# Window attention and spectral filter over eight images: the forward transform folded about its middle, tokens moved in seven strips, and the ends of attention reordered

## The chip, the cores and the metric

One core of a Trainium2 chip runs the whole kernel in one launch. The metric is the device time of an execution in microseconds (us); the value of a kernel is the median over its runs.

## What is computed

The input x is 8 images of 128 channels and 56 x 56 tokens in float32. The reference, cut to what matters:

```python
x = x + conv(_ln_c(x))             # norm over channels, window attention
t = _to_tokens(x)                  # (8, 3136, 128)
t = t + ffn(_ln_t(t))              # norm over channels, spectral filter
# conv: q, k, v = proj(x); 7 x 7 windows of 64 tokens each
logit = q_win @ k_win.T;  r_idx = top_k(logit, 4)
o = softmax(q_h @ k_sel.T * SCALE) @ v_sel          # 8 heads of 16, 4 windows of keys
out = (o + depthwise3x3(v)) @ W_o + b_o
# ffn: causal convolution of the tokens with 16 filters over 3136 tokens by
# rfft / irfft of padded length, mixed by M_phi_plus, M_phi_minus and M_u
```

The Fourier transform is done by matrix products in two levels. Token t = 32 n + r, with n in 0..97 and r in 0..31; the first level transforms over n, for each r and each channel, into 99 frequencies of a circle of 196 points. Phase and sum over r ("join") come in a later stage.

## The kernel before, in words

`attention_and_dft` handles the images one after the other, `filter_and_product` and `inverse_and_store` follow, and neither is changed. Channels lie on the 128 partitions, tokens along the row. An image's tokens are seven strips of 448 (`image(v, k)`), a strip is seven windows of 64. Each engine runs its own list (`whole_image` in each block), written out by hand and tied by semaphores, so the order of the work is the order of the code.

For each image `b` the order is:

1. Queries, keys and values. TensorE projects strip k (L486, L487, L495) and turns the values' strip into token rows (`tokens`, L423). ScalarE writes queries (L618) and values (L623, L624), VectorE writes keys `kT` (L769) and spreads the token rows (`spread_tokens`, L763). Window means give the four chosen windows.
2. Attention, 49 windows. GpSimd gathers keys (`gather`, L346) and copies values (`copy_values`, L358), TensorE makes scores (`scores`, L432, four row tiles of 32), transposes (L444) and products (`values`, L460); VectorE takes maxima (`maxima`, L688), reciprocals (L705) and normalises (L709), and adds the taps of the 3 x 3 convolution between (`positional`, L698, L701). ScalarE does the exponentials (L595) and copies the transposed probabilities (L604). GpSimd adds both parts (`add_positional`, L368).
3. `project` (L471) and `residual` (L713) strip by strip, and woven in, the second norm, `norm_step(b, 1, k)`: centre (L399), square and copy (L580, L581), variance (L405), deviation (L587), reciprocal (L678), spread (L414), scale (L673) into `xn`.
4. The forward transform. TensorE transposes 32 slices of `xn` with a step of 32 tokens (L527) into eight pieces, copied to `utok` by VectorE (L801) and ScalarE (L636) in turn. Then 16 matmuls (L538): `dft[:, c, :]` of 98 x 99, cosines for c = 0 and sines for c = 1, against 512 columns of `utok`. Two banks alternate, and VectorE (L807) and ScalarE (L649) empty one each. Woven in, from the fifth on, is the next image's first norm, `norm_step(b + 1, 0, k)`, with the window sums (L681). SyncE stores four quarters of the spectrum (L320).

SyncE also stores the image's tokens (L313) when all strips are done, and then loads the next image (L267), each as one transfer. The instructions that feed the window sums into the projections (L478, L479) open step 1 of the next image. Of the later stages the texts use one line only: L945 and L946, where GpSimd lays out the filters.

The transform before, in its own lines:

```python
src = xn[:, t0:t0 + RF * (NA - 1) + 1:RF]
last = nc.tensor.transpose(ps[0:NA, 4 + t % 4, r * C:(r + 1) * C], src, ident[:])
nc.tensor.matmul(ps[0:NFA, q % 2, :], dft[:, c, :], utok[:, 4 * grp:4 * grp + 4, :],
                 start=True, stop=True).then_inc(dft_ready, 1)
```

## Time and profile before

| what | us |
|---|---|
| median of 3 runs | 3281.91 |
| lowest, highest | 3273.21, 3283.76 |
| profiled execution, its own time | 3280.25 |
| its span | 3278.4 |
| busy: TensorE matmul, weight load | 3038.6, 2326.7 |
| busy: VectorE, ScalarE, GpSimd | 2250.3, 2018.6, 853.7 |

The span runs from the first to the last instruction of one profiled execution; the execution's own time also holds what lies around it. A busy figure is an average over stages with different limits. The attention stage fills the first 1886 us.
### The profile page before, as it was taken

The numbers are of one execution on the slowest core, as the hardware profiler recorded it, in microseconds if no ns is written. First come the engines' busy times: TensorE is split into PE (matmuls) and PEld (weight loads), VectorE is DVE, ScalarE is ACT, GpSimd is POOL, SyncE is SP. The second block draws the span as 40 slices with busy tenths as digits, with TensorE's granted clock in tenths as the row PEclk, the third lists the DMA queues.
The fourth block names the chain that finished last, engine by engine and source line by source line (L and its number), as shares of the span: only waits on it lengthen the run. The fifth ranks groups of instructions, "written<-read, shape, count | busy, mean of one in ns | idle before, by whom it ended". The sixth has DMA issues, their size and how long they took to land. (4 is left out here: it accounts for less than half of the span.)

```text
span 3278.4 us, 149972 instructions
## 1 busy us (share of the span) xinstructions
PE 3038.6 (93%) x63612; PEld 2326.7 (71%) x63612; DVE 2250.3 (69%) x4158; ACT 2018.6 (62%) x4288; POOL 853.7 (26%) x2721
## 2 busy tenths in 40 slices
PE   6999999989989989989899857999999999999898
PEld 3765756746747747657657514888888888888798
DVE  4877867867868868768778648666666666666344
ACT  5866867858858758768668547555555555555210
POOL 3632623604505405315225200111111111111000
PEclk9999999999999999999999977999999999999899
DMA  1221221221222122122212272232323323232698
GB/s 39 49 67 59 49 76 50 49 80 46 48 81 45 41 84 48 38 87 49 65 59 49 65 122 62 71 87 86 87 83 88 88 84 90 85 87 82 153 253 256
DMA packets 210051, 261.44 MB, mean 80 GB/s; under 512 B 28617, under 2 KB 187797, under 8 KB 201051
## 3 DMA queue, kind: packets, MB, share of 16 engines
q1 hardware_dynamic: 209371, 251.71, 28.6%
q8 instruction: 508, 8.32, 1.1%
q14 instruction: 172, 1.41, 0.2%
HBM read 122.17 MB, written 78.08 MB: 61 GB/s over the span
## 5 line engine op out<-in xcount | busy, mean ns | idle before, releaser
L1351 DVE COPY gf<-psb 128x512 f32<-128x512 f32 x800 | 515.6, 686 | 321.9 <-PE psb L1183 313.2
L595 ACT ACTIVATE shared<-ps,nmax 128x256 f32<-128x256 f32 x1568 | 616.0, 476 | 191.8 <-DVE nmax L688 190.4
L1290 ACT ACTIVATE gf<-psb 128x512 f32<-128x512 f32 x800 | 435.6, 595 | 441.1 <-PE psb L1183 440.9
L688 DVE TENSOR_REDUCE nmax<-ps 128x2 f32<-128x512 f32 x784 | 505.4, 686 | 174.7 <-PE ps L432 173.6
L346 POOL COPY ksel<-kT 128x64 f32 x1568 | 321.9, 247 | 621.3 <-DVE kT L769 585.2
L1183 PEld LDWEIGHTS psb<-vcur,ms 114*128 114x128 bf16 x12800 | 400.6, 98 | 80.7 <-issue 77.9
L1183 PE MATMUL psb<-vcur,ms 114*128 114x64 bf16 x12800 | 444.9, 193 | 9.4 <-issue 8.3
L444 PE MATMUL ps<-ident,shared 128*128 128x128 f32 x3136 | 440.2, 284 | 8.8 <-ACT probT L604 5.7
L444 PEld LDWEIGHTS ps<-ident,shared 128*128 128x128 f32 x3136 | 344.7, 143 | 145.6 <-issue 136.5
L604 ACT ACTIVATE probT<-ps 128x512 f32<-128x512 f32 x784 | 431.8, 619 | 3.0 <-PE ps L444 3.0
L358 POOL COPY vsel<-vtok 64x256 f32 x784 | 320.3, 434 | 434.9 <-PE ps L460 429.7
L1191 PE MATMUL psb<-gf,ux 128*32 128x128 f32 x12672 | 429.7, 276 | 0.4 <-issue 0.4
L432 PE MATMUL ps<-ksel,shared 32*128 32x256 f32 x3136 | 369.4, 437 | 27.9 <-DVE vtok L763 15.9
L1191 PEld LDWEIGHTS psb<-gf,ux 128*32 128x32 f32 x12672 | 322.5, 109 | 25.3 <-issue 1.4
L701 DVE SCALAR_TENSOR_TENSOR xn<-vpad,lw,xn 128x448 f32<-128x448 f32 x448 | 283.5, 633 | 4.0
L460 PE MATMUL ps<-probT,vsel 128*32 128x64 f32 x12544 | 261.9, 222 | 3.1 <-issue 2.6
L460 PE MATMUL ps<-probT,spar 128*32 128x64 f32 x12544 | 256.3, 219 | 3.5 <-issue 2.6
L432 PEld LDWEIGHTS ps<-ksel,shared 32*128 32x128 f32 x3136 | 201.2, 188 | 74.4 <-issue 20.8
L460 PEld LDWEIGHTS ps<-probT,vsel 128*32 128x32 f32 x12544 | 196.4, 109 | 69.6 <-issue 68.4
L1138 POOL COPY ux<-ux 128x512 f32<-128x512 f32 x50 | 30.8, 616 | 814.6 <-DVE ux L1335 814.6
L705 DVE RECIPROCAL rinv<-ps 128x64 f32<-128x64 f32 x392 | 215.1, 549 | 15.3 <-PE ps L460 15.0
L460 PEld LDWEIGHTS ps<-probT,spar 128*32 128x32 f32 x12544 | 209.9, 110 | 6.8 <-issue 6.0
(132 smaller groups left out, 3633.8 us busy)
## 6 DMA issues: line engine op xcount, KB each, us to landing
vsel<-vtok SPq DMA_DIRECT2D x784, 64.0 KB, 2.0
spectrum_scratch<-shared SPq DMA_DIRECT2D x32, 792.0 KB
product_scratch<-zst SPq DMA_DIRECT2D x99, 256.0 KB, 3.3
xin<-spectrum_scratch SPq DMA_DIRECT2D x49, 512.0 KB, 5.4
mix<-const_part_join_dram SPq DMA_DIRECT2D x49, 512.0 KB, 4.8
yin<-product_scratch SPq DMA_DIRECT2D x48, 384.0 KB
xs<-in_x_dram SPq DMA_DIRECT2D x8, 1568.0 KB, 6.7
x_scratch<-xs SPq DMA_DIRECT2D x8, 1568.0 KB, 5.2
```

The costliest lines, as they stand in the source:

```text
L346: last = nc.gpsimd.tensor_copy(ksel[:, u, j * WT:(j + 1) * WT], kT[:, bass.ds(n * WT, WT)])
L358: last = nc.gpsimd.tensor_copy(vsel[0:WT, u, j // 2].rearrange("p e c -> p (e c)"), vtok[:, bass.ds(routed[j], 1)].rearrange("p a e c -> p ...
L432: nc.tensor.matmul(ps[:, hp, 0:TOPK * WT], qz[rows, w].rearrange("p s t -> p (s t)"), ksel[rows, w % NBUF, :], start=True, stop=True).then ...
L444: last = nc.tensor.transpose(ps[:, 4 + a, (2 * h + kt) * C:(2 * h + kt + 1) * C], prob[:, w % 2, 2 * a + h, kt * C:(kt + 1) * C], ident[:])
L460: last = nc.tensor.matmul(ps[rows, 6 + w % 2, total * WT:(total + 1) * WT], spar[:, eo, :] if total else vsel[:, u, kt, eo, rows], probT[: ...
L595: nc.scalar.activation(prob[:, w % 2, hp, :], ps[:, hp, 0:TOPK * WT], ACT.Exp, bias=nmax[:, w % 2, hp:hp + 1]).then_inc(exp_done, 1)
L604: nc.scalar.activation(probT[:, w % 2, 2 * a:2 * a + 2].rearrange("p a b c -> p (a b c)"), ps[:, 4 + a, :], ACT.Copy).then_inc(t_evac1 if ...
L688: nc.vector.tensor_reduce(nmax[:, w % 2, 2 * a:2 * a + 2], ps[:, 2 * a:2 * a + 2, 0:TOPK * WT], AX.X, ALU.max, negate=True).then_inc(max_d ...
L1183: last = nc.tensor.matmul(ps[:, 2 + blk % 4, 64 * e:64 * e + 64], ms[:, odd, 8 * blk + e, :], vcur[:, z, odd, :], start=True, stop=True)
L1191: last = nc.tensor.matmul(ps[32 * g:32 * g + 32, 6 + f, i * C:(i + 1) * C], turned(z, f, jl, 2 * odd + c), gf[:, odd, f * 2 * JL + 2 * jl ...
L1290: nc.scalar.activation(dst, src, ACT.Copy).then_inc(g_evac1, 1)
L1351: nc.vector.tensor_copy(dst, src).then_inc(g_evac0, 1)
```

## The change

The first level of the transform is folded: cos is even and sin is odd about the middle of its circle of 196 points, and for n and 98 - n the factors of an even frequency are equal (cosine) or opposite (sine), those of an odd one the reverse. So the sums s(n) = x(n) + x(98 - n) and differences d(n) = x(n) - x(98 - n), n = 1..48, carry everything, and one matrix of 50 rows serves the sums (with n = 0 and 49) and one of 49 rows the differences (with n = 0). Sums lie in rows 0 to 49 of `utok`, differences in rows 64 to 112, in the two row halves of TensorE. VectorE makes the sums, GpSimd the differences (four instructions each, eight r at a time), ScalarE copies the two ends. The result lies in the memory of the keys (`kspace`), is transposed from there, and ScalarE alone copies the eight transposed pieces. For odd frequencies the two results stand for each other's parts, and the table `join` of the later stage is reordered to match.

The next image's first two strips of the first norm begin inside the end of the second norm. Tokens are stored and loaded strip by strip. The first projection stands ahead of the last window's product; keys are projected a strip ahead; the first scores and their maxima stand ahead of the last spread of tokens.

```diff
+FOLD = 64 + NA // 2
+    fold = np.zeros((FOLD, NFA), np.float32)
+    fold[0:50, 0::2], fold[0:50, 1::2] = np.cos(ang)[0:50, 0::2], -np.sin(ang)[0:50, 1::2]
+    fold[64:FOLD, 1::2], fold[64:FOLD, 0::2] = np.cos(ang)[0:49, 1::2], -np.sin(ang)[0:49, 0::2]
+    wf[:, :, :, 1::2] = wf[:, ::-1, :, 1::2].copy()
...
+        kspace = sb("kspace", [C, RF * FOLD])
+        kT = kspace[:, 0:T]
+        folded = kspace[:].rearrange("p (r n) -> p r n", n=FOLD)
+        strided = xn[:].rearrange("p (n r) -> p n r", r=RF)
...
# SyncE
-                    sp.wait_ge(x2_ready, 7 * b + 7)
-                    sp.dma_start(x2_d[bass.ds(b, 1)].rearrange("a c t -> (a c) t"), xs[:]).then_inc(x2_stored, 16)
-                    if not final:
-                        load_image(b + 1)
+                    for k in range(NW + 1):
+                        if k < NW:
+                            store_strip(b, k)
+                        if k and not final:
+                            load_strip(b + 1, k - 1)
...
# GpSimd
+                nc.gpsimd.memset(kspace[:, T:], 0.0).then_inc(fold_ends, 2)
...
+                    pool.wait_ge(normed, 14 * b + 14 + FREE)
+                    for g in range(4):
+                        rows = slice(8 * g, 8 * g + 8)
+                        nc.gpsimd.tensor_tensor(folded[:, rows, 65:FOLD].rearrange("p r n -> p n r"), strided[:, 1:49, rows],
+                                                strided[:, 97:49:-1, rows], ALU.subtract).then_inc(fold_diff, 1)
...
# TensorE
-                    pe.wait_ge(vt_done, 28 * b + 28)
-                    pe.wait_ge(v_done, 7 * b + 7)
                     for k in range(NWIN + 2):
                         if k < NWIN:
                             scores(b, k)
+                        if k == 0:
+                            pe.wait_ge(vt_done, 28 * b + 28)
+                            pe.wait_ge(v_done, 7 * b + 7)
+                        if k == NWIN + 1:
+                            project(b, 0)
...
-                    pe.wait_ge(o_evac, NWIN * b + NWIN + 2)
-                    project(b, 0)
-                    for k in range(NW + 2):
+                    for k in range(NW):
                         if k + 1 < NW:
                             project(b, k + 1)
                         norm_step(b, 1, k)
+                    if not final:
+                        centre_strip(b + 1, 0, 0)
+                    variance(b, 1, NW - 1)
+                    spread(b, 1, NW - 2)
+                    if not final:
+                        centre_strip(b + 1, 0, 1)
+                        variance(b + 1, 0, 0)
+                    spread(b, 1, NW - 1)
...
+                    for t in range(8):
+                        if t % 2 == 0:
+                            pe.wait_ge(fold_sum, 4 * b + t // 2 + 1)
+                            pe.wait_ge(fold_diff, 4 * b + t // 2 + 1)
+                        if t >= 4:
+                            pe.wait_ge(ut_evac, 8 * b + t - 3)
+                        for r in range(4):
+                            last = nc.tensor.transpose(ps[0:FOLD, 4 + t % 4, r * C:(r + 1) * C], folded[:, 4 * t + r, :], ident[:])
+                        last.then_inc(tr_ready, 1)
+                    for grp in range(NGROUP):
+                        pe.wait_ge(ut_evac, 8 * b + grp + 1)
+                        if grp:
+                            pe.wait_ge(u_evac0, 8 * b + grp + FREE)
+                            pe.wait_ge(u_evac1, 8 * b + grp + FREE)
+                        for z, rows in enumerate((slice(0, 50), slice(64, FOLD))):
+                            nc.tensor.matmul(ps[0:NFA, z, :], dft[rows, :], utok[rows, 4 * grp:4 * grp + 4, :],
+                                             start=True, stop=True).then_inc(dft_ready, 1)
...
# ScalarE
+                    for t in range(8):
                         act.wait_ge(tr_ready, 8 * b + t + 1)
+                        nc.scalar.activation(utok[:, 4 * t:4 * t + 4, :].rearrange("p a b -> p (a b)"), ps[0:FOLD, 4 + t % 4, :], ACT.Copy).then_inc(ut_evac, 1)
...
# VectorE
+                    maxima(b, 0)
                     spread_tokens(b, NW - 1)
...
+                    for g in range(4):
+                        rows = slice(8 * g, 8 * g + 8)
+                        nc.vector.tensor_tensor(folded[:, rows, 1:49].rearrange("p r n -> p n r"), strided[:, 1:49, rows],
+                                                strided[:, 97:49:-1, rows], ALU.add).then_inc(fold_sum, 1)
```

How the rows move. TensorE, from the end of the second norm into the transform; before (L414 spread, L527 transposes, L538 transform, L399 centre, L405 variance):

```order
L399 MATMUL ps<-xs,centre_mat 128x448
L405 MATMUL ps<-sq,qmean 32x112 x4
L414 MATMUL ps<-rstd,qspread 128x112 x4
L405 MATMUL ps<-sq,qmean 32x112 x4
L414 MATMUL ps<-rstd,qspread 128x112 x8
L527 MATMUL ps<-ident,xn 98x128 x32
L538 MATMUL ps<-shared,dft 99x512 x5
L399 MATMUL ps<-xs,centre_mat 128x448
L538 MATMUL ps<-shared,dft 99x512
L399 MATMUL ps<-xs,centre_mat 128x448
L405 MATMUL ps<-sq,qmean 32x112 x4
L538 MATMUL ps<-shared,dft 99x512
```

The same place now (L428 centre, L436 variance, L448 spread, L582 transposes, L590 transform):

```order
L428 MATMUL ps<-xs,centre_mat 128x448
L436 MATMUL ps<-sq,qmean 32x112 x4
L448 MATMUL ps<-rstd,qspread 128x112 x4
L582 MATMUL ps<-ident,kspace 113x128 x32
L590 MATMUL ps<-shared,dft 99x512 x4
L428 MATMUL ps<-xs,centre_mat 128x448
L436 MATMUL ps<-sq,qmean 32x112 x4
L448 MATMUL ps<-rstd,qspread 128x112 x4
L590 MATMUL ps<-shared,dft 99x512 x2
L428 MATMUL ps<-xs,centre_mat 128x448
L436 MATMUL ps<-sq,qmean 32x112 x4
L448 MATMUL ps<-rstd,qspread 128x112 x4
```

Two strips of the next norm stand ahead of the transposes, and each pair of transform matmuls is followed by a step of the norm, where before one matmul was, with five ahead of the first step and three behind the last.

VectorE, from the end of the first step into attention; before (L763 token rows, L769 keys, L688 maxima, L698 and L701 taps):

```order
L769 TENSOR_SCALAR kT<-ps,bk 128x448
L763 COPY vtok<-ps 64x4x4x16 x2
L763 COPY vtok<-ps 64x3x4x16 x2
L763 COPY vtok<-ps 64x4x4x16 x2
L763 COPY vtok<-ps 64x3x4x16 x2
L688 TENSOR_REDUCE nmax<-ps 128x2 x2
L698 TENSOR_SCALAR xn<-vpad,lw,lb 128x448
L701 SCALAR_TENSOR_TENSOR xn<-vpad,lw,xn 128x448
L688 TENSOR_REDUCE nmax<-ps 128x2 x2
```

and now (L851 token rows, L857 keys, L776 maxima, L786 and L789 taps):

```order
L857 TENSOR_SCALAR kspace<-ps,bk 128x448
L851 COPY vtok<-ps 64x4x4x16 x2
L851 COPY vtok<-ps 64x3x4x16 x2
L851 COPY vtok<-ps 64x4x4x16 x2
L851 COPY vtok<-ps 64x3x4x16 x2
L776 TENSOR_REDUCE nmax<-ps 128x2 x2
L851 COPY vtok<-ps 64x4x4x16 x2
L851 COPY vtok<-ps 64x3x4x16 x2
L786 TENSOR_SCALAR xn<-vpad,lw,lb 128x448
L789 SCALAR_TENSOR_TENSOR xn<-vpad,lw,xn 128x448
L776 TENSOR_REDUCE nmax<-ps 128x2 x2
```

The last keys stand one spread of tokens earlier, and the first window's maxima stand ahead of the last spread.

## Rows read from the trace of the kernel before

**Rows 1.** SyncE's timeline; stretch: length, busy PE, PEld, DVE, ACT, POOL, granted clock, DMA.
```profile
462.75 0.36 SPq L313 DMA_DIRECT2D x_scratch<-xs  x1
695.38 0.35 SPq L313 DMA_DIRECT2D x_scratch<-xs  x1
...
470.10:504.70 34.60, 32.10 (x191) 15.21 (x191) 21.03 (x33) 15.63 (x33) 0.00 (x0) 0.95 0.33 118
```
**Rows 2.** Timeline of TensorE, end of attention.
```profile
446.79 1.77 PE L471 MATMUL ps<-oT,wo 128*128 128x448 f32 x4 [0.91 <-DVE oT L709]
```
**Rows 3.** Timeline of TensorE, transposes, transform and the next image's first projection.
```profile
470.10 5.39 PE L527 MATMUL ps<-ident,xn 128*98 128x128 f32 x32 [0.74 <-DVE xn L673]
...
494.35 1.10 PE L538 MATMUL ps<-shared,dft 98*99 98x512 f32 x2
495.29 0.92 PE L399 MATMUL ps<-xs,centre_mat 128*128 128x448 f32 x2
...
496.89 1.10 PE L538 MATMUL ps<-shared,dft 98*99 98x512 f32 x2
...
504.66 0.39 PE L478 MATMUL ps<-xsum,wqkv 128*128 128x49 f32 x2 [0.89 <-ACT shared L649]
```
**Rows 4.** Timeline of VectorE, one step of the woven norm.
```profile
496.27 0.68 DVE L807 COPY shared<-ps 99x512 f32<-99x512 f32 x1
497.02 0.62 DVE L673 TENSOR_TENSOR xn<-xc,ps 128x448 f32<-128x448 f32 x1
497.56 0.85 DVE L678 RECIPROCAL rstd<-std 128x112 f32<-128x112 f32 x1
498.32 0.56 DVE L681 TENSOR_REDUCE xsum<-xn 128x7 f32<-128x448 f32 x1
```
**Rows 5.** Timeline of TensorE inside attention: four score matmuls, eight transposes.
```profile
596.72 0.71 PE L432 MATMUL ps<-ksel,shared 32*128 32x256 f32 x8
597.36 1.09 PE L444 MATMUL ps<-ident,shared 128*128 128x128 f32 x8
```
**Rows 6.** Lines L701, L358 and L368: duration ns least/median/most.
```profile
L701 DVE SCALAR_TENSOR_TENSOR xn<-vpad,lw,xn x448: 585/589/855, 68.9 to 1835.2; 128x448 f32<-128x448 f32 x150
...
L358 POOL COPY vsel<-vtok x784: 392/396/882, 66.4 to 1829.8; 64x256 f32 x196
...
L368 POOL TENSOR_TENSOR oT<-oT,xn x56: 1122/1131/1139, 97.3 to 1840.1; 128x448 f32<-128x448 f32 x56
```
**Rows 7.** Groups by line: a GpSimd copy in runs of three, a ScalarE copy, a table load.
```profile
L946 POOL COPY phix<-deltas 98x96 f32<-98x96 f32 x1 | 0.7, 742 | 0.0
...
L636 ACT ACTIVATE shared<-ps 98x512 f32<-98x512 f32 x32 | 19.1, 598 | 58.0 <-PE ps L527 58.0
...
L643 ACT ACT_TABLE_LOAD x1 | 1.3, 1283 | 0.0
```
**Rows 8.** Timelines of TensorE, VectorE and GpSimd, last tokens to the first transposes of attention.
```profile
524.56 0.63 PE L423 MATMUL ps<-ident,vwin 128*128 128x128 f32 x4 [0.38 <-ACT vwin L623]
527.18 0.71 PE L432 MATMUL ps<-ksel,shared 32*128 32x256 f32 x8 [1.99 <-DVE vtok L763]
529.27 2.22 PE L432 MATMUL ps<-ksel,shared 32*128 32x256 f32 x8 [1.38 <-ACT shared L595]
531.42 1.97 PE L444 MATMUL ps<-ident,shared 128*128 128x128 f32 x8
...
530.79 1.42 DVE L688 TENSOR_REDUCE nmax<-ps 128x2 f32<-128x512 f32 x2 [0.30 <-PE ps L432]
...
524.32 2.42 POOL L346 COPY ksel<-kT 128x64 f32 x12 [76.11 <-DVE kT L769]
```
**Rows 9.** Table of stretches: thin stretches, where the column after GpSimd's is the granted clock.
```profile
470.00:473.00 3.00, 2.90 (x14) 2.77 (x15) 0.80 (x3) 0.60 (x1) 0.00 (x0) 0.53 0.61 151
...
531.00:534.00 3.00, 3.00 (x19) 2.09 (x16) 1.79 (x3) 2.48 (x6) 2.61 (x9) 0.50 0.35 76
```
**Rows 10.** Groups by line: a clearing of a buffer by GpSimd.
```profile
L332 POOL MEMSET vpad<- 128x3364 f32 x1 | 2.9, 2902 | 0.3 <-POOLq L1528 0.3
```

More of the change, by code:

```diff
@@ new lines, in spread @@
+                def spread(b, which, k):
+                    n = 14 * b + 7 * which + k
+                    if which and k == 0:
+                        pe.wait_ge(o_evac, NWIN * b + NWIN + 2)
+                    pe.wait_ge(inverted, n + 1)
+                    pe.wait_ge(normed, n + FREE)
+                    for j in range(4):
+                        rows = slice(32 * j, 32 * j + 32)
+                        last = nc.tensor.matmul(ps[:, 4 + j, 0:QT], qspread[rows, :], rstd[rows, n % 2, :], start=True, stop=True)
+                    last.then_inc(spread_ready, 1)
@@ L417, in tokens @@
+                    if 1 <= k <= NW:
+                        variance(b, which, k - 1)
+                    if k >= 2:
+                        spread(b, which, k - 2)
                 def tokens(b, k):
```

284 lines of the change are left out of this document (156 added, 128 removed).

## The prediction

> **What bounds the kernel now.** I read the timeline of SyncE's queue first: the same store of a finished image is issued at 462.75 and at 695.38, so one of the eight images takes 232.6 us [rows 1]. Of these 152 lie between the first scores at 527.18 [rows 8] and the next image's first projection (446.79 + 232.6) [rows 2]: the 49 windows of attention, which the change leaves alone; so are the filters, the products and the inverse transform. What it touches are three seams of an image, and there the timelines of TensorE and VectorE and the table of stretches count.
>
> Seam one, the end of attention: TensorE sits idle for 0.91 us, until VectorE has normalised the last window, before it may project [rows 2]. Seam two, from the last normalised strip of the second norm (TensorE's transposes start at 470.10) to the next image's projections (504.66), is 34.6 us, in which TensorE is busy for 32.1 [rows 1, 3]: 32 transposes, then 16 transform matmuls with the next image's first norm woven between. TensorE bounds this stretch, so halving the transform's matmuls should count, and VectorE, with 21.0 us busy, is the next limit. Seam three, the start of attention: after the last token transposes (524.56) TensorE waits 1.99 us for VectorE to spread tokens, then for the first exponentials [rows 8].
>
> **The change, part by part.**
>
> *End of attention.* The first projection goes ahead of the last window's product, and its residual ahead of that window's reciprocal. TensorE's work is the same and fills the gap of 0.91 us [rows 2]; everything behind it (centre, square, the table load) moves along. The strip's sum of attention and positional part is long done, so the new place adds no wait. VectorE's residual sits ahead of the last reciprocal, while TensorE still runs that window's product. Gain 0.9 us times 8 = 7.2; ends 0.5 and 1.2.
>
> *Second norm.* Two strips of the next image now start inside the tail of the second norm, where TensorE was waiting anyway. I cost this at nothing (ends -0.5 and +0.8 us an image): one reciprocal of 0.85 us [rows 4] now stands on VectorE between the last normalised strip and the first sum, but GpSimd's first difference, which is longer, runs beside it and covers it.
>
> *Loads and stores in seven pieces.* SyncE issues 14 transfers for 2. One issue is 0.36 us [rows 1], so at most 5.0 us of issuing, spread over the second norm, and behind it in the queue stand only the spectrum stores, due later. The next image's first strip is wanted only at the end of the second norm, which lasts 23.3 us (446.79 to 470.10) [rows 2, 3]. Cost nothing; were that cover gone, each late strip would cost a transfer's latency.
>
> *The fold.* New work: VectorE makes four sums and GpSimd four differences, of 384 elements each, all from xn. No row has this shape. The nearest on VectorE is the positional tap with two operands from the buffer, 448 elements, 0.585 us at the least [rows 6]; with 384 I take 0.5. The nearest on GpSimd is the addition of 448 elements, 1.131 us [rows 6], whose ratio of 2.52 ns an element gives 0.97. From above I bound GpSimd by the copy of 96 elements in runs of three, 0.742 us, 7.7 ns an element [rows 7]: 2.97 us each. From below I take half of the addition's rate, as for a one-source copy. I take 0.97, because that row has the same operation and runs of eight.
> Do the two engines run beside each other? The rows say no. A tap that mostly takes 0.589 reaches 0.855, and GpSimd's copy that mostly takes 0.396 reaches 0.882 [rows 6]: the excess of 0.49 is about a tap's length. Each blocks the other for about an instruction. So a pair is 0.97 + 0.5, with hand-over 1.54 us, and four pairs end 6.3 us after the last normalised strip (with 0.15 to start); side by side it would be 4.3. The Trainium skill, page "SBUF — State Buffer", section "Who interferes with whom", says that a VectorE instruction with two SBUF inputs and a GpSimd instruction that reads SBUF exclude each other for a whole instruction. The trace agrees with that, by the 0.882 beside 0.396; it speaks against this change. Another rule speaks against it too: the Trainium skill, page "GPSIMD Engine Reference", section "Performance pitfalls for Q7 kernels", puts 50% on reads stepping over 8 bytes. The subtraction's steps of 452 bytes are on the write side, and no run here shows their price; were writes to pay the same, my estimate would be 3241 us.
>
> *Transposes.* 32 as before, in four batches of eight behind the four pairs. A batch of eight takes 1.09 us at the full clock [rows 5] and 1.97 at the lower [rows 8]; the last one ends at 6.3 + 1.1 = 7.4. ScalarE copies all eight pieces, 0.598 each [rows 7], two in 1.2 us beside a pair of 1.54: it keeps up.
>
> *Transform.* 16 matmuls at full height, one in 0.94 us (494.35 to 495.29) [rows 3], become 16 of half height, in pairs on separate halves of the rows. Is a pair one or two long? Four score matmuls of 32 rows and 256 columns, on separate quarters, take 0.64 us (596.72 to 597.36) [rows 5]; one after the other at 0.94 for 512 columns they would be 1.9. So row tiles do run together, with about 0.2 us for a weight load that nothing hides. For a pair I take 1.06; ends 0.94 and 1.88.
> A group is then 1.06 and the norm's centre, variance and spread, 0.85 + 0.33 + 0.42 = 1.60 (495.29 to 496.89) [rows 3]: 2.66. VectorE in the same step: copy 0.75, scale 0.54, reciprocal 0.76, sum 0.5 (496.27 to 498.8) = 2.55 [rows 4], now in every step and not in every other. The two nearly balance; I take 2.75. The sequence from the last normalised strip: 7.4; first pair 1.06; its copies 0.7, since the next pair needs both freed banks; six groups 16.5; last pair 1.06; last spread, scale and sum 1.65. Sum 28.4 against 34.6.
> TensorE idles about 2 us before the first batch and stays thin until the last. Even now the granted clock is 0.53 in 470 to 473 and 0.50 in 531 to 534 [rows 9], the lower level of 1.2 GHz, both behind thin stretches. I take 0.7 us more for batches at 1.97 (ends 0 and 2.5). That gives 29.1: gain 5.5 us, times the 7 transitions = 38.5.
>
> *Start of attention.* Keys are projected one strip ahead, so the last keys are written 2.7 us earlier and GpSimd gathers before 524.32 [rows 8]; ScalarE's first strip in turn begins 0.8 later, which I expect to leave 0.5 at the end. The first scores follow the token transposes at about 525.7 instead of 527.18, and the first maxima run before the last spread of tokens, which now ends near 528.6. Second scores 528.6 for 529.27, transposes 529.4 for 531.42, but the second maxima only about 0.9 earlier [rows 8]. The gain lies between 0.9 and 2.2; I take 1.6, times 8 = 12.8.
>
> *Once.* The last image has no norm to hide the copies: a pair and its copies are 1.06 + 0.75, eight of these 14.5 us, as long as the sixteen matmuls (15.0), but the fold is added, and ScalarE's table load of 1.283 [rows 7] now holds up the second pair, and VectorE's weights hold up others: I take 3.5 (ends 0 and 6). GpSimd's clearing of 480 columns, by a row of 2.902 for 3364 [rows 10], puts 0.4 ahead of the start.
>
> Sum: -7.2 - 38.5 - 12.8 + 3.5 + 0.4 = -54.6. The profiled execution took 3280.25 us, its span 3278.4, the median of the three runs 3281.91, so the sum stands within 2 us of the median. Forecast **3225 us** (3280.25 - 54.6 = 3225.65).
>
> **Rivals.**
> *The fold is cheap* (no exclusion that matters, clock kept): 2.0 + 0.7 less in 7 images and 2.0 in the last, 21 us in all, 3204. For it: the contended copies are few; against it: both engines here read the same tile back to back. 0.13.
> *The row halves don't overlap.* A pair is 1.88, eight of them 0.82 more in each image, 52 us in all: 3278, no change. For it: a wide matmul is two instructions, and the second half queues behind both of the first; against it: the score row has the same form. 0.12.
> *GpSimd's subtraction becomes the bound, and the kernel is slower.* Place: its four instructions ahead of the four batches. Its writes are single elements with wide gaps. Write at 7.7 ns (the copy's row) plus 2.52 for the reads makes 10.2 ns an element, 3.9 us each, 11.8 more in each of 8 images: 3225 + 94 = 3319. It decides from 54.6 / 8 / 4 = 1.7 us over 0.97 on, about 2.7 each. Against it: the runs of eight in the reads, and that the 96-element copy has runs of three. 0.08.
> *GpSimd at 1.5 to 1.7 us*, between: some 0.6 more, four times, in 8 images, 19 us: 3244. 0.09.
>
> **How the numbers follow.** The forecast has 0.58, with its own range of 3207 to 3242 from the ends above. The range 3198 to 3262 takes in the cheap fold and the slower GpSimd, and leaves out 0.12 + 0.08. A measurement of this kernel tells about 0.3% (10 us) from no change. Faster: 0.58 + 0.13 + 0.09 and 0.03 of the halves' rival (partial overlap) = 0.83; same: 0.08, the rest of it and a piece of the last; slower 0.09.
>
> **What would show it.** A period of about 224.5 us by the stores of one strip. Each difference near 1.0 us and alternating with the sums; if the sums last 0.5 and the differences 1.0 and both overlap, the exclusion was wrong. Pairs near 1.06 from the first half to the centre matmul; 1.9 means no overlap. Groups 2.75 apart: longer with VectorE saturated means that its copy in every step is the bound. The gap before the first projection gone; second scores 3.5 us or so behind the token transposes. The forecast fails if differences pass 1.7 us or if pairs run one half after the other.

## The result, and the profile after

The changed kernel takes 3261.15 us, the median of six runs (3256.55 to 3265.71), where the kernel before took 3282.29 beside it (3273.21 to 3283.76). The ratio is 0.9936, with a 95% interval of 0.9921 to 0.9951: 21 us faster (16 to 26 by the interval), where the prediction had 55. Its profiled execution took 3260.28 us, with a span of 3258.5 (20 under the 3278.4 of before), and its mean granted clock was 0.955 of 2.4 GHz, against 0.967 before. The kernel does less work and TensorE does it at a lower clock.

SyncE's timeline gives the length of an image, by the store of the first strip:

```profile
445.44 2.32 SPq L286 DMA_DIRECT2D x_scratch<-xs  x2
...
673.94 2.33 SPq L286 DMA_DIRECT2D x_scratch<-xs  x2
```

673.94 - 445.44 = 228.5 us, where it was 232.6 [rows 1] and 224.5 had been forecast. What follows goes through the changed kernel seam by seam: the end of the second image, and from 499.00 us on the start of the third.

TensorE at the end of attention. The last window's product (L502) now has the first projection (L513) ahead of it, and the gap of 0.91 us [rows 2] is gone:

```profile
443.67 1.02 PE L513 MATMUL ps<-oT,wo 128*128 128x448 f32 x2
444.62 0.65 PE L502 MATMUL ps<-probT,vsel 128*32 128x64 f32 x32
...
446.50 0.92 PE L428 MATMUL ps<-xs,centre_mat 128*128 128x448 f32 x2
```

The fold, first by source line with the duration in ns as least, median and most over all 32 instructions, for VectorE's sums:

```profile
L899 DVE TENSOR_TENSOR kspace<-xn x32: 816/1568/1599, 242.4 to 1844.7; 128x384 f32<-128x384 f32 x32
```

and GpSimd's differences:

```profile
L409 POOL TENSOR_TENSOR kspace<-xn x32: 996/1455/1468, 241.9 to 1845.5; 128x384 f32<-128x384 f32 x32
```

VectorE's timeline at the same place:

```profile
467.84 0.62 DVE L750 TENSOR_TENSOR xn<-xc,ps 128x448 f32<-128x448 f32 x1 [1.01 <-PE ps L448]
468.38 0.85 DVE L757 RECIPROCAL rstd<-std 128x112 f32<-128x112 f32 x1
469.14 5.42 DVE L899 TENSOR_TENSOR kspace<-xn 128x384 f32<-128x384 f32 x4
```

An undisturbed sum lasts 0.82 and an undisturbed difference 1.00; most show 1.57 and 1.46, since each waits for the other engine. The last sum ends at 469.14 + 5.42 = 474.56, which is 6.1 us after the last normalised strip (468.46). The forecast had 6.3.

TensorE from the transposes to the next image's projections:

```profile
470.40 6.62 PE L582 MATMUL ps<-ident,kspace 128*113 128x128 f32 x32 [2.63 <-DVE kspace L899]
476.96 1.10 PE L590 MATMUL ps<-shared,dft 50*99 50x512 f32 x4
479.05 1.10 PE L590 MATMUL ps<-shared,dft 50*99 50x512 f32 x4 [0.99 <-DVE shared L907]
480.09 1.02 PE L428 MATMUL ps<-xs,centre_mat 128*128 128x448 f32 x2
...
481.78 0.68 PE L590 MATMUL ps<-shared,dft 50*99 50x512 f32 x2
```

```profile
495.41 1.10 PE L590 MATMUL ps<-shared,dft 50*99 50x512 f32 x4 [0.63 <-DVE shared L907]
496.65 0.49 PE L448 MATMUL ps<-rstd,qspread 32*128 32x112 f32 x8
499.00 0.39 PE L520 MATMUL ps<-xsum,wqkv 128*128 128x49 f32 x2 [1.85 <-DVE xsum L761]
...
500.27 1.70 PE L533 MATMUL ps<-xn,wqkv 128*128 128x448 f32 x2
501.77 1.70 PE L525 MATMUL ps<-xn,wqkv 128*128 128x448 f32 x2
```

A pair of half-height matmuls takes 1.04 us (479.05 to 480.09; forecast 1.06), and groups stand 2.73 apart (479.05 to 481.78; forecast 2.75; first to last pair of the seven, 479.05 to 495.41, six groups, 16.36). So the transform went as forecast. But look at the last two rows. A projection of 448 columns, 0.91 to 0.92 at the full clock, now takes 1.70. The table of stretches has the granted clock in the column after GpSimd's:

```profile
470.00:473.00 3.00, 2.60 (x12) 2.63 (x13) 3.00 (x4) 1.14 (x2) 3.00 (x3) 0.50 0.01 3
...
495.00:500.00 5.00, 2.60 (x18) 1.45 (x19) 3.81 (x7) 0.95 (x3) 0.00 (x0) 1.00 0.43 156
500.00:502.00 2.00, 2.00 (x5) 0.99 (x4) 0.68 (x1) 0.14 (x1) 0.00 (x0) 0.56 0.57 219
502.00:504.00 2.00, 2.00 (x5) 0.62 (x5) 0.49 (x1) 1.34 (x2) 0.00 (x0) 0.58 0.00 0
525.00:528.00 3.00, 2.99 (x16) 2.08 (x16) 2.77 (x5) 0.97 (x3) 2.74 (x9) 0.50 0.12 27
```

The same table in the kernel before, for the five microseconds that end one microsecond into the projections:

```profile
500.66:505.66 5.00, 4.11 (x20) 1.78 (x17) 2.65 (x5) 1.54 (x4) 0.00 (x0) 1.00 0.33 128
```

Before, the tail of the transform kept TensorE busy for 4.11 us of these 5.00, and the projections ran at 1.00. In the changed kernel the tail is thin, 2.60 of 5.00 with an idle stretch of 1.85 at its end, and the clock drops to 1.2 GHz just as the projections start. They are the densest stretch of the seam, and TensorE bounds them. The Trainium skill, page "TensorE: Matmul & The Clock Gate", section "Why this matters for your kernels", asks that there be no long idle gaps of TensorE between bursts of matmuls, because its clock then goes back to the lower level. The trace agrees that it drops, by 0.56 behind the thin tail and 1.00 behind the full one, and no gap in this tail is longer than 1.85 us.

TensorE at the start of attention, after the last token transposes:

```profile
521.02 0.63 PE L465 MATMUL ps<-ident,vwin 128*128 128x128 f32 x4 [0.86 <-DVE vtok L851]
521.58 0.71 PE L474 MATMUL ps<-ksel,shared 32*128 32x256 f32 x8
525.01 1.24 PE L474 MATMUL ps<-ksel,shared 32*128 32x256 f32 x8 [2.72 <-DVE vtok L851]
526.18 1.97 PE L486 MATMUL ps<-ident,shared 128*128 128x128 f32 x8
```

From the last sums (499.00) to the last token transposes it is 22.02 us, where it was 524.56 - 504.66 = 19.90 [rows 3, 8]. The first scores come straight behind, as meant, but the second ones 3.99 us after the tokens, where they came 4.71 after them, and the transposes 5.16 after, where it was 6.86 (forecast 4.0 and 4.8). What follows is slower: the clock is 0.50 from 525 on, and the first products come 10.67 us after the tokens, where it was 11.20.

And the last image, where no norm lies between the groups:

```profile
1852.69 1.10 PE L590 MATMUL ps<-shared,dft 50*99 50x512 f32 x4 [2.30 <-ACT shared L727]
...
1859.61 2.03 PE L590 MATMUL ps<-shared,dft 50*99 50x512 f32 x4 [0.85 <-DVE shared L907]
1862.49 2.03 PE L590 MATMUL ps<-shared,dft 50*99 50x512 f32 x4 [0.85 <-DVE shared L907]
```

A group is 2.88 us instead of the 1.81 of the prediction, since a pair takes 2.03 at the lower clock.

**The ledger.** I read the same landmarks off TensorE's and VectorE's timelines in all eight images of both profiled executions and added up each stretch:

| stretch, us over all images | before | after | difference | forecast |
|---|---|---|---|---|
| start, until the first sums (L478, now L520) | 40.8 | 43.0 | +2.2 | +0.4 |
| last sums to last token transposes | 162.1 | 180.7 | +18.5 | 0 |
| to the first products of attention | 90.7 | 85.4 | -5.3 | -12.8 with the next row |
| to the last transposes of attention | 1102.1 | 1107.3 | +5.2 | |
| to the first centre matmul | 50.4 | 39.3 | -11.1 | -7.2 |
| to the last normalised strip | 172.6 | 175.4 | +2.8 | 0 |
| to the next image's sums (7 times) | 244.3 | 210.0 | -34.3 | -38.5 |
| last image, to the copied spectrum | 22.7 | 29.9 | +7.2 | +3.5 |
| everything later | | | -5.2 | 0 |
| sum | | | -20.0 | -54.6 |

The row of 1102 varies by up to 3.7 us between images of one execution, so I read nothing from its 5.2 alone. The expectation of end_alone below has 38.8 and -11.6 for the row after it; the rows themselves come to 39.3 and -11.1.

### The profile page after: what moved, and what is told of

The parts are those of the page before. It is cut to its first block and busy times, and to the rows that moved or that the text cites. A ratio compares the mean times of both kernels' runs of the same rounds, so it can differ in the third digit from the quotient of the medians.

```text
span 3258.5 us, 150488 instructions
## 1 busy us (share of the span) xinstructions
PE 3017.4 (93%) x63612; PEld 2324.6 (71%) x63612; DVE 2266.4 (70%) x4158; ACT 2034.8 (62%) x4336; POOL 893.1 (27%) x2754
## 5 line engine op out<-in xcount | busy, mean ns | idle before, releaser
L776 DVE TENSOR_REDUCE nmax<-ps 128x2 f32<-128x512 f32 x784 | 504.2, 684 | 179.6 <-PE ps L474 178.8
L368 POOL COPY ksel<-kspace 128x64 f32 x1568 | 316.6, 243 | 388.7 <-DVE kspace L857 360.1
L789 DVE SCALAR_TENSOR_TENSOR xn<-vpad,lw,xn 128x448 f32<-128x448 f32 x448 | 284.8, 636 | 4.0
L502 PE MATMUL ps<-probT,vsel 128*32 128x64 f32 x12544 | 264.0, 224 | 1.1 <-issue 0.8
L502 PE MATMUL ps<-probT,spar 128*32 128x64 f32 x12544 | 257.3, 221 | 1.9 <-issue 1.4
L502 PEld LDWEIGHTS ps<-probT,vsel 128*32 128x32 f32 x12544 | 198.1, 111 | 73.8 <-issue 72.8
L502 PEld LDWEIGHTS ps<-probT,spar 128*32 128x32 f32 x12544 | 211.7, 111 | 4.1 <-issue 3.7
```

Source lines behind the costliest of these rows:

```text
L368: last = nc.gpsimd.tensor_copy(ksel[:, u, j * WT:(j + 1) * WT], kT[:, bass.ds(n * WT, WT)])
L502: last = nc.tensor.matmul(ps[rows, 6 + w % 2, total * WT:(total + 1) * WT], spar[:, eo, :] if total else vsel[:, u, kt, eo, rows], probT[: ...
L776: nc.vector.tensor_reduce(nmax[:, w % 2, 2 * a:2 * a + 2], ps[:, 2 * a:2 * a + 2, 0:TOPK * WT], AX.X, ALU.max, negate=True).then_inc(max_d ...
```

## The experiments

The theory after the result: the fold itself earns what it was forecast to, and a lower clock takes some 20 us of it back, in the projections, in the last image and in the start of attention, where the clock was already low before the change. Rivals: the reordered start of attention costs something by itself; the fold's contention between VectorE and GpSimd is what's missing. Each run of a variant is compared with runs of the kernel before on the same chip; a difference in us is the ratio's distance from 1, times the median of before there.

**start_as_before.** The changed kernel with the start of attention in its old order.

```diff
-                    keys(0)
                     for k in range(NW):
...
-                        if k + 1 < NW:
-                            keys(k + 1)
+                        keys(k)
...
+                    pe.wait_ge(vt_done, 28 * b + 28)
+                    pe.wait_ge(v_done, 7 * b + 7)
                     for k in range(NWIN + 2):
...
-                    maxima(b, 0)
```

> The changed kernel with the start of attention put back: keys projected behind the queries, no scores ahead of the last spread of tokens, maxima in their old place. Theory (the clock took the gain): the reorder gained nothing net in the changed kernel, so this one takes the same time within 4 us (about 3258 to 3266 us); from the last token transposes to the last window it is as long as with the reorder, and the projections are 0.5 us an image shorter, since ScalarE is no longer late. Rival (the reorder pays 1.6 us an image as forecast, and something else ate the gain): 12 us slower than the changed kernel, about 3274 us.

3254.93 us (3249.71 to 3259.17), ratio 0.991 (0.9894 to 0.9927). Undoing the reorder makes the changed kernel no slower. The median is 6 us lower, but the intervals of the two ratios overlap, so a gain isn't shown. From the last sums to the last tokens it is 21.5 us in five of the eight images and 23.0 in three.

**warm_tail.** Two matmuls into a free bank behind the last spread of the woven norm, where TensorE is idle.

```diff
+                def filler(count, bank, lo, hi):
+                    for _ in range(count):
+                        nc.tensor.matmul(ps[:, bank, lo:hi], ident[:], wqkv[:, 0:hi - lo], start=True, stop=True)
...
+                    if not final:
+                        filler(2, 3, QT, QT + 384)
```

> The changed kernel with two extra matmuls of 384 columns on TensorE behind the last spread of the next image's norm, whose results nobody reads. Theory (TensorE's thin tail at the end of the transform lets its clock fall to 1.2 GHz in the next projections): granted clock 1.00 in the projections, from the window sums to the last token transposes 20.4 us for 22.4, so 7 times 1.6 to 2.0 us = 11 to 14 us less than the changed kernel, about 3248 us. Rival (the projections are longer because keys go first and ScalarE starts late): no change, 3261 us, or some us more for the extra work.

3239.05 us (3232.99 to 3241.17), ratio 0.9863 (0.9844 to 0.9881): 22 us under the changed kernel for two matmuls more. TensorE's timeline:

```profile
493.93 0.49 PE L452 MATMUL ps<-rstd,qspread 32*128 32x112 f32 x8
494.35 1.56 PE L422 MATMUL ps<-wqkv,ident 128*128 128x384 f32 x4
496.28 0.39 PE L524 MATMUL ps<-xsum,wqkv 128*128 128x49 f32 x2 [0.37 <-DVE xsum L767]
...
497.55 0.92 PE L537 MATMUL ps<-xn,wqkv 128*128 128x448 f32 x2
```

and its table of stretches:

```profile
497.40:502.00 4.60, 4.60 (x14) 2.17 (x13) 2.03 (x7) 2.94 (x6) 0.00 (x0) 1.00 0.25 91
```

The added matmuls (L422) fill the hole, the clock stays at 1.00, the projection is back at 0.92, and the stretch from sums to tokens is 20.38 us in each of images 2 to 8. Over all images it is 165.2, against 180.7: 15.5 of the 22.

**warm_tail_small.** The same two instructions with 16 columns in place of 384, as a control.

```diff
-                        filler(2, 3, QT, QT + 384)
+                        filler(2, 3, QT, QT + 16)
```

> Control for warm_tail: the same two added matmuls at the same place behind the last spread of an image, but of 16 columns in place of 384, so that the instruction stream is the same and TensorE is hardly occupied by them. Theory 1 (warm_tail's 22 us came from TensorE being occupied, which kept the clock at 2.4 GHz through the next projections): no gain over the changed kernel, 3256 to 3266 us, the granted clock of the projections 0.5 to 0.6 at their start again. Rival (two more instructions there change which work comes first, and the clock is an accompaniment): about 3239 us as warm_tail.

3256.83 us (3255.89 to 3257.53), ratio 0.9941 (0.9919 to 0.9964). The gain is gone, and the clock of the projections is low again:

```profile
501.00:503.00 2.00, 2.00 (x4) 0.97 (x4) 0.68 (x1) 0.12 (x2) 0.00 (x0) 0.55 0.54 209
```

Over all images the stretch from sums to tokens is 177.5 us, against 165.2 with 384 columns. So it was TensorE's occupation and not the instructions' presence. With this the cause of the largest loss is shown.

**fold_vector.** All eight instructions of the fold on VectorE.

```diff
-                        nc.gpsimd.tensor_tensor(folded[:, rows, 65:FOLD].rearrange("p r n -> p n r"), strided[:, 1:49, rows],
...
+                        nc.vector.tensor_tensor(folded[:, rows, 65:FOLD].rearrange("p r n -> p n r"), strided[:, 1:49, rows],
...
```

> The changed kernel with VectorE making the differences as well as the sums, GpSimd none. Theory (the two engines exclude each other, so a pair costs 1.0 + 0.46 us): eight instructions of VectorE at about 0.46 each end some 1.7 us earlier than the four pairs. If the fold's end sets the transposes' end, 1.7 us an image less, 14 us in all, 3247 us. Rival (TensorE at 1.2 GHz, 2.0 us for a batch of eight transposes, sets it): only the first batch starts some 0.3 us earlier, 2 to 4 us in all, 3258 us. If there were no exclusion, VectorE alone would be later than both side by side.

3263.88 us (3261.96 to 3272.61), ratio 0.9948 (0.993 to 0.9966): no different from the changed kernel. VectorE's timeline:

```profile
471.98 0.74 DVE L893 TENSOR_TENSOR kspace<-xn 128x384 f32<-128x384 f32 x1
472.57 0.80 DVE L895 TENSOR_TENSOR kspace<-xn 128x384 f32<-128x384 f32 x1
473.22 0.80 DVE L893 TENSOR_TENSOR kspace<-xn 128x384 f32<-128x384 f32 x1
```

Undisturbed, they follow each other at about 0.66 us, more than I had taken, and eight of them end 6.0 us after the last normalised strip, against 6.1. The exclusion is real, but sharing the fold between two engines gains nothing over one.

**warm_all.** warm_tail, and the same matmuls at the other thin places: three ahead of the transposes, one after the first pair, one after each pair of the last image, four between the first and the second scores.

```diff
                         if k == 0:
+                            filler(4, 6, 0, 384)
...
+                    filler(3, 1, 0, 384)
                     pe.wait_ge(fold_ends, 2 * b + 4)
...
+                        if grp == 0 or final:
+                            filler(1, 3, QT, QT + 384)
```

> The changed kernel with extra matmuls of 384 columns, whose results nobody reads, wherever TensorE waits: two behind the last spread, three ahead of the transposes, one behind the first pair and one behind each pair of the last image, four between the first and the second scores. Theory (the clock is what took the gains): beyond the 11 to 14 us of the tail, batches of transposes at full clock save about 1 us an image, the first windows of attention 2 us an image, the last image 5 us: together 35 to 40 us less than the changed kernel, about 3223 us. Rival (the waits themselves, not the clock, set these stretches): no more than the tail's gain, or slower by the fillers where they delay work, 3250 us or more.

3221.44 us (3216.83 to 3232.23), ratio 0.9823 (0.9801 to 0.9846): 58 us under the kernel before and, by the medians, 40 under the changed one. The first products of attention come 9.12 us after the tokens instead of 10.67 (9.33 at most), and the first transform pair 5.29 us after the first transposes instead of 5.26 to 6.65.

**before_new_start.** The kernel before with the reordered start of attention alone.

```diff
+                    keys(0)
                     for k in range(NW):
...
+                        if k + 1 < NW:
+                            keys(k + 1)
...
+                    maxima(b, 0)
```

> The kernel before with the reordered start of attention alone: the next strip's keys ahead of a strip's queries, the first window's scores and maxima ahead of the last tokens' copies. No fold. The prediction gave this term -1.6 us an image, -12.8 us: 3270 us. The ledger of the two traces shows nothing for it (from the first values on, the stretch of attention came out as before), and start_as_before was not slower than the changed kernel. Theory 1 (worth nothing on the path): within 4 us of the kernel before of this call. Rival (the prediction's term holds where the projections are at full clock, and only the change's fold took it away): 10 to 14 us faster.

3279.55 us (3268.6 to 3285.41, 12 runs) beside 3278.38 of 17 runs, ratio 1.0006 (0.9993 to 1.0019): nothing, against the -12.8 of the prediction. TensorE's timeline:

```profile
528.13 0.63 PE L423 MATMUL ps<-ident,vwin 128*128 128x128 f32 x4 [0.86 <-DVE vtok L770]
528.69 0.71 PE L432 MATMUL ps<-ksel,shared 32*128 32x256 f32 x8
532.12 1.24 PE L432 MATMUL ps<-ksel,shared 32*128 32x256 f32 x8 [2.72 <-DVE vtok L770]
533.29 1.97 PE L444 MATMUL ps<-ident,shared 128*128 128x128 f32 x8
```

The order moved as meant: here too the transposes come 5.16 us after the tokens. But ScalarE's later first strip costs 0.48 us in the projections (20.38 for 19.90), the early scores leave a gap of 2.72 behind them, and in six of eight images the first products come 10.68 us after the tokens, where they came 11.07 to 11.79 before.

**before_warm_start.** The kernel before with added matmuls and nothing else: three ahead of the first scores, two behind them.

```diff
                     pe.wait_ge(q_done, 14 * b + 14)
+                    filler(3, 6, 0, 384)
                     pe.wait_ge(vt_done, 28 * b + 28)
...
+                        if k == 0:
+                            filler(2, 6, 0, 384)
```

> The kernel before with three matmuls of 384 columns put ahead of the first window's scores, while TensorE waits for the last copies of tokens, and two more between the first and the second scores. Nothing is left out; they only add. In the kernel before the clock is granted at 1.2 GHz about where attention begins (0.50 in 531:534, rows 9), and after these waits TensorE is the engine that the first transposes wait for. Theory 1 (the clock is set by how thinly TensorE is occupied just before, and the low clock has a price there of 1.5 to 2 us an image): granted clock near 1.00 from the first scores on, the kernel 12 to 16 us faster than before, 3266 to 3273 us. Rival A (the start of attention is set by VectorE's maxima and GpSimd's differences, whatever TensorE's clock): within 4 us of before. Rival B (the added matmuls stand in front of the scores and only delay them): 8 x 0.8 = 6 us slower.

3260.36 us (3250.52 to 3264.59), ratio 0.9945 (0.9925 to 0.9965): 18 us faster, about as much as the whole change. TensorE's timeline:

```profile
524.88 2.10 PE L394 MATMUL ps<-wqkv,ident 128*128 128x384 f32 x6
526.99 0.71 PE L436 MATMUL ps<-ksel,shared 32*128 32x256 f32 x8
527.63 1.56 PE L394 MATMUL ps<-wqkv,ident 128*128 128x384 f32 x4
529.12 1.69 PE L436 MATMUL ps<-ksel,shared 32*128 32x256 f32 x8
530.73 1.10 PE L448 MATMUL ps<-ident,shared 128*128 128x128 f32 x8
```

The transposes take 1.10 instead of 1.97 [rows 8], the clock in 531:534 is 1.00 instead of 0.50 [rows 9], and the first products come 9.83 us after the tokens in every image: 78.6 in all, against 90.7. That is 12.1 of the 18 us. So the low clock made the stretch that I had meant to shorten by a new order 1.5 us longer in each image.

**warm_all_start_as_before.** warm_all with the old order of the start; three matmuls ahead of the first scores and two behind.

```diff
-                    keys(0)
...
+                    filler(3, 6, 0, 384)
+                    pe.wait_ge(vt_done, 28 * b + 28)
+                    pe.wait_ge(v_done, 7 * b + 7)
...
-                            filler(4, 6, 0, 384)
+                            filler(2, 6, 0, 384)
```

> The kernel with all the added matmuls (warm_all, 3221.4 us), with the order of the start of attention as in the kernel before: queries ahead of keys, the first scores behind the last copies of tokens, no early maxima; three added matmuls stand ahead of the first scores and two behind them. From the last sums to the first values warm_all took 20.38 + 9.12 = 29.5 us in each of images 1 to 7. Theory 1 (the reorder of the start is worth nothing on the path, and its gain was lost to the clock only in part): 28.5 to 30.5 us for the same stretch, the time within 5 us of warm_all, 3216 to 3226. Rival (the reorder is worth its 1.6 us an image once the clock is full, as the prediction had it; the low clock hid it): 31 us or more for that stretch, and the time 12 us above warm_all, about 3234.

3214.73 us (3214.51 to 3232.27), ratio 0.9822 (0.98 to 0.9844), the same as warm_all within the intervals. From sums to first products it is mostly 19.90 + 9.83 = 29.73, against mostly 29.50 in warm_all. At the full clock the new order is worth 0.2 us an image up to that point, and nothing that shows in the time.

**end_alone.** The kernel before with the reordered end of attention alone.

```diff
+                        if k == NWIN + 1:
+                            project(b, 0)
...
-                    pe.wait_ge(o_evac, NWIN * b + NWIN + 2)
-                    project(b, 0)
...
+                        if k == NWIN + 2:
+                            residual(b, 0)
```

> The kernel before with the reordered end of attention alone: the first projection ahead of the last window's product, its residual ahead of that window's reciprocal. The prediction gave this term -0.9 us an image, -7.2 us: 3272 us or so beside 3279. The ledger of the two traces gives more: from the last transposes of probabilities to the first centre matmul, summed over the eight images, 50.4 us in the kernel before and 38.8 in the changed one, -11.6. Theory 1 (the end of attention pays what the ledger shows): 7 to 12 us faster, that stretch near 4.9 us in each image. Rival (what is gained there only lets TensorE idle longer elsewhere): within 3 us of before.

3272.45 us (3265.27 to 3275.67), ratio 0.9956 (0.9939 to 0.9972): 14 us faster, 9 to 20 by the interval. In its profiled execution the stretch itself comes to 42.4 us, against 50.4, and to 4.9 in four of the eight images. That is 8.0 us; where the rest of the 14 comes from isn't shown.

**fold_alone.** The changed kernel with both ends of attention as before.

```diff
-                    keys(0)
...
-                        if k == NWIN + 1:
-                            project(b, 0)
...
+                    pe.wait_ge(o_evac, NWIN * b + NWIN + 2)
+                    project(b, 0)
...
-                    maxima(b, 0)
```

> The changed kernel with both ends of attention as in the kernel before, so that the fold, the copies by ScalarE, the strips in seven pieces and the next image's first norm started earlier are all that is left of the change. The prediction gave these -38.5 + 3.5 + 0.4 = -34.6 us. By the ledger the seam itself gained 34.3 us, and 12 to 16 of them were lost again in the next image's projections, whose clock fell, 7 in the last image and 2 at the start. Theory 1: 10 to 16 us faster than before, 3263 to 3269, with projections of 21.5 us instead of 19.90 in most images. Rival (the loss in the projections belongs to the reordered start and not to the fold): 25 us or more faster, projections at 19.90.

3265.46 us (3262.14 to 3266.18), ratio 0.9935 (0.992 to 0.995): 21 us faster (16 to 26), between the theory's 10 to 16 and the rival's 25, so the time fits neither. The projections tell the two apart: 21.5 or 21.6 us in five of images 2 to 8 and 22.9 in two, against 19.90. They add up to 176.5, 14 more than before, with no reordered start in this kernel. So most of that loss belongs to the fold.

**before_warm_both.** before_warm_start with three more matmuls ahead of the transposes.

```diff
+                    filler(3, 1, 0, 384)
                     pe.wait_ge(normed, 14 * b + 14 + FREE)
```

> before_warm_start with three more matmuls of 384 columns ahead of the 32 transposes of the kernel before (bank 1), which then find TensorE at 1.2 GHz (0.53 in 470:473, rows 9). Nothing is left out. This is the kernel before with the clock kept at both of its thin places, to be set beside warm_all_start_as_before, which is the same with the fold and the end of attention: the difference is what these two are worth at the full clock. Theory 1: the transposes take about 4.5 us instead of 6.5 and the seam, from the last normalised strip to the next projections, some 33 us: 6 to 10 us faster than before_warm_start (which was 18 under before), ratio to before about 0.992, and the fold with the end of attention is then worth about 35 us or more. Rival (the transposes are held by their copies and not by the clock, and the matmuls put ahead delay them): within 3 us of before_warm_start.

3273.84 us (3266.52 to 3279.71), ratio 0.9966 (0.9953 to 0.9978). My theory missed here: it is 7 us slower than before_warm_start by the ratios, where I had 6 to 10 faster. The intervals of the two ratios overlap a little, but the traces show the loss in its place: from the last normalised strip to the next sums, with the last image, 274.8 us against 267.2. TensorE's timeline:

```profile
469.01 3.78 PE L394 MATMUL ps<-wqkv,ident 128*128 128x384 f32 x6
472.62 3.66 PE L535 MATMUL ps<-ident,xn 128*98 128x128 f32 x32
```

and VectorE's:

```profile
469.12 0.62 DVE L681 TENSOR_TENSOR xn<-xc,ps 128x448 f32<-128x448 f32 x1 [0.67 <-PE ps L418]
```

The transposes are quicker, 3.66 for 5.39 [rows 3], but their strip was ready at 469.74, and they wait until 472.62 behind three matmuls that themselves ran at the low clock. Added matmuls pay only where TensorE is idle anyway for as long as they last. In warm_all the same three stand in the 6 us of the fold, where nothing waits for TensorE.

## Why the prediction was wrong, by its steps

*The step that failed* is the price of a thin TensorE. The prediction saw the low clock behind both thin stretches of the kernel before [rows 9], and it saw that the fold leaves TensorE thin around its batches of transposes ("until the last"). It put the whole price of the clock at 0.7 us an image, on the transposes. It did not ask what runs just behind the new thin tail. That is the next image's projections, and they cost 18.5 us. Of these warm_tail gave back 15.5; the other 3 are about what the reordered start costs there by itself (165.9 in before_new_start against 162.1). The same omission is in the last image (+7.2 for +3.5), whose pairs run at 2.03; in warm_all, where the clock stays up there, its row is 23.9 and not 29.9.

*Start of attention, -12.8.* Missed altogether, and the second step that failed: before_new_start measures +2 (-2 to +6). The instants of the prediction nearly came out (second scores 4.0 us after the tokens, transposes 5.2 for 4.8). What failed is that the prediction took earlier transposes for time gained. Three pairs of profiled executions differ in this order (the pair of warm_all also in how many matmuls are added at the start). In us over the eight images, new order and old:

| | sums to tokens | to the first products | to the last transposes | together |
|---|---|---|---|---|
| before_new_start, before | 165.9, 162.1 | 82.6, 90.7 | 1105.2, 1102.1 | 1353.7, 1354.9 |
| changed kernel, start_as_before | 180.7, 176.8 | 85.4, 91.9 | 1107.3, 1099.4 | 1373.4, 1368.1 |
| warm_all, warm_all_start_as_before | 166.0, 161.7 | 73.3, 78.6 | 1101.8, 1098.8 | 1341.1, 1339.1 |

Each time the projections take some 4 us more, the way on to the first products 5 to 8 us less, and the 49 windows 3 to 8 us more. All six executions with the new order have 1101.5 to 1107.8 us in the windows, the seven with the old one 1098.8 to 1102.5. What is gained ahead of the first products is gone by the end of the windows, at the full clock too, so it isn't the clock that the reorder failed by. What lengthens the windows is open. The clock has a price of its own there, which the prediction left out: added matmuls gained 18 us in the kernel before, the new order nothing.

*End of attention, -7.2.* Right in mechanism, too small: the ledger has -11.1, end_alone 9 to 20 in time and 8.0 in the stretch itself. The gap of 0.91 was the typical image; in two images the stretch was 7.4 and 7.9 us and not 5.8.

*The fold.* Right: the two engines exclude each other, a pair costs what one stretched difference lasts, 1.46 (forecast 1.54), and it ends 6.1 us after the last strip (6.3). The Trainium skill, page "SBUF — State Buffer", section "Who interferes with whom", says that a VectorE instruction with two SBUF inputs contends with a GpSimd instruction that reads SBUF, and that the ports which they share are an exclusive lock. The trace agrees, by 0.82 and 1.00 undisturbed beside 1.57 and 1.46. fold_vector shows that this didn't matter, since VectorE alone needs as long. The prediction's two sizes were 0.5 and 0.97; a sum is in truth 0.66 from start to start.

*Transform.* Right: pair 1.04, group 2.73, and the halves overlap. The seam came to 30.54 in the image shown where I had 29.1. The 1.4 more are the batches at the lower clock (first pair at 8.5 us for 8.1), the second pair 2.09 behind the first for 1.76, and from the last pair to the next sums 3.59 for 2.71. Over seven images it is -34.3 for -38.5.

*Second norm and strips, 0.* Small: +2.8 in the ledger, inside the ends given.

*Rivals.* The halves do overlap, and GpSimd's difference alone lasts 1.00 and never 1.7, so neither of these came. The time between came by a road that none of the rivals described. The 3261 us lie just inside the range of 3198 to 3262, whose upper part was drawn for a slower GpSimd; that it holds the measurement is luck.

With the clock kept, the fold and the end of attention are worth 58 - 18 = 40 us (warm_all_start_as_before less before_warm_start); the terms forecast for them, with those of the last image and the start, sum to -41.8. That comparison is between two runs' ratios, each with some 7 us of interval, and the added matmuls of the tail, of the last image and ahead of the transposes stand on one side only.

What stays open: why the 49 windows are longer with the new order, the -5.2 in the later stages, which no run isolates, and the 2.2 at the start, for which the clearing of 0.50 us (forecast 0.4) accounts only in part. In the changed kernel's first norm a centre matmul still takes 1.86 at 32.44 us, which is the lower clock; in the kernel before one took 1.02 at 31.46.

## What to carry to other kernels

When a change thins TensorE out, look at what runs next behind each new idle stretch. If it is dense, price it at the lower clock as well as the full one: here that was 15 of the 34 us that the fold had gained. Where the clock is already low behind a wait, a few matmuls into a free bank, placed in time in which TensorE has nothing to do, can be worth more than a new order: five of them in each image gained 18 us in the kernel before, and the changed kernel with such matmuls at all its thin places is 58 us under it. They should end before what they precede is ready; three in front of ready transposes cost 7 us. And an instant that comes earlier is a gain only if the stage behind it ends earlier too: the new order brought the transposes forward by 1.7 us in each image and the time by nothing.

## What the runs showed of the hardware

A fully busy TensorE may stay at 1.2 GHz. In the profiled execution of warm_all_start_as_before the last image's groups with their added matmuls ran like this (table of stretches):

```profile
1820.00:1825.00 5.00, 5.00 (x10) 1.12 (x10) 1.56 (x7) 0.60 (x1) 0.00 (x0) 0.50 0.41 149
1825.00:1830.00 5.00, 5.00 (x10) 1.42 (x8) 2.15 (x8) 1.19 (x2) 0.00 (x0) 0.50 0.43 156
```

In warm_all the same groups, with TensorE as good as fully busy too, ran at the full clock:

```profile
1820.00:1825.00 5.00, 4.99 (x18) 1.46 (x14) 2.71 (x9) 1.75 (x3) 0.00 (x0) 1.00 0.59 214
```

In the first the clock fell in the five microseconds ahead of these rows (mean 0.73), behind an idle gap of TensorE of 1.69 us; in warm_all the gap at that place was 1.46. These are one execution each, and why the clock didn't rise again in the first is open; that execution is also the longest of its kernel's five runs.

Transposes raise the clock. In the kernel before nothing but transposes runs on TensorE from 470.10 to 475.49, and the clock goes from 0.53 in 470:473 [rows 9] to 0.90 in the three microseconds after:

```profile
473.00:476.00 3.00, 2.49 (x20) 2.24 (x18) 2.01 (x3) 1.67 (x3) 0.00 (x0) 0.90 0.86 364
```

The Trainium skill, page "TensorE: Matmul & The Clock Gate", section "Part 4: PE-mode transpose", says that transposes don't count as activity in the way that matmuls do and that the full clock doesn't engage for them. The trace differs for these float32 transposes, by the rise from 0.53 to 0.90 while they alone ran, and eight of them take 1.97 us at the lower clock [rows 8] and 1.09 at the full one [rows 5].

An addition on VectorE of 384 elements whose writes step over 452 bytes takes 0.66 us from start to start (fold_vector), where a tap of 448 elements lasts 0.59 [rows 6]. On GpSimd the same steps cost nothing that shows: 1.00 against the 0.97 scaled from an addition in sequence.
